# Query weights ahead of the second token block, and that block's layer norm beside the first unit's steps

## The edit

The loads of the first pair's query weights go ahead of the second token block. Block 1's layer norm, latent keys and their turn leave the stretch ahead of unit 0 and are placed among its steps; those of blocks 2 and 3 are placed anew, in the same pattern for all three blocks: mean after step 4k+1 (for block 1 after step 3), mean of squares after step 4k+2 (for block 1 right behind the mean), latent keys ahead of step 4k, their turn behind it. ScalarE takes a block's squared mean and root directly behind step 4k+3, and VectorE squares blocks 1 to 3 alone. The second pair's fold and queries move to steps 12 to 14. Six filler matmuls (`keep_busy`) stand where block 1's means stood.

```diff
...
-SQ_ACT = (1024, 2048, 0, 1024)
+SQ_ACT = 1024
...
-    MEAN1 = [M0, PS[1][:, 0:512], M0, M1]
-    MSQ1 = [M1, PS[1][:, 512:1024], M1, M0]
-    KEYS1 = [UA, UA, M0, M1]
-    TURN1 = [UB, UB, M0, M1]
+    MEAN1 = [M0, M0, M1, M0]
+    MSQ1 = [M1, M1, M0, M1]
+    KEYS1 = [UA, M0, M1, M0]
+    TURN1 = [UB, M0, M1, M0]
...
             e.dma_start(out=WKV, in_=wkv_d).then_inc(d_wkv, 16)
-            load_x(1)
             e.dma_start(out=WKU[:, 0:256], in_=wku_d[:, 0:256]).then_inc(d_wku, 16)
             e.dma_start(out=WQ[0], in_=wq_d[0]).then_inc(d_wq[0], 16)
             e.dma_start(out=WQ[1], in_=wq_d[1]).then_inc(d_wq[0], 16)
+            load_x(1)
             e.memset(kvt.rearrange("p (k c) -> p k c", c=192)[:, :, 64:128], 1.0).then_inc(g_init, 1)
             load_x(2)
             load_x(3)
...
-                if tb == 1:
-                    e.wait_ge(v_kv, 1)
-                if tb >= 2:
+                if tb > 0:
...
             def kv_turn(tb):
                 e.wait_ge(v_kv, tb + 1)
-                if tb == 1:
-                    e.wait_ge(v_kvt, 1)
...
             kv_turn(0)
-            first_mean(1)
-            first_mean_sq(1)
+            keep_busy(6)
             e.wait_ge(v_var, 1)
             e.wait_ge(a_msq, 1)
             e.wait_ge(v_mb, 1)
             fold_q(0)
-            kv(1)
             queries(0, PS[0][:, 0:512])
-            kv_turn(1)
 
 
             for h in range(NKC):
-                if h == 1:
-                    e.wait_ge(v_var, 2)
-                    e.wait_ge(v_mb, 2)
-                    e.wait_ge(a_msq, 2)
-                if h == 8:
-                    e.wait_ge(v_var, 3)
-                    first_mean(3)
-                    kv_turn(2)
+                if h in (4, 8, 12):
+                    kv(h // 4)
+                attend(0, h)
+                if h == 3:
+                    e.wait_ge(v_wat, 2)
+                    first_mean(1)
+                    first_mean_sq(1)
+                if h in (4, 8, 12):
+                    kv_turn(h // 4)
+                if h in (5, 9):
+                    e.wait_ge(v_var, (h + 3) // 4)
+                    first_mean((h + 3) // 4)
+                if h in (6, 10):
+                    e.wait_ge(v_kvt, (h + 2) // 4)
+                    first_mean_sq((h + 2) // 4)
                 if h == 12:
-                    kv(3)
-                    kv_turn(3)
-                attend(0, h)
-                if h in (1, 2):
-                    e.wait_ge(v_wat, 2)
-                    first_mean(2, 4 * h - 4, 4 * h)
-                if h in (3, 4):
-                    first_mean_sq(2, 4 * h - 12, 4 * h - 8)
-                if h in (6, 7):
-                    kv(2, 4 * h - 24, 4 * h - 20)
-                if h in (9, 10):
-                    e.wait_ge(v_kvt, 3)
-                    first_mean_sq(3, 4 * h - 36, 4 * h - 32)
-                if h == 13:
                     e.wait_ge(v_kvt, NTB)
                     e.wait_ge(v_var, NTB)
                     fold_q(1)
-                if h == 15:
-                    queries(1, M0)
+                if h in (13, 14):
+                    queries(1, M0, 4 * h - 52, 4 * h - 48)
...
             def square(tb):
                 e.wait_ge(d_xb[tb], 16)
-                if tb >= 2:
-                    e.wait_ge(p_sq, tb - 1)
-                n = SQ_ACT[tb]
-                e.activation(SQ1[tb % 2][:, 0:n], xh[:, tb * 4096:tb * 4096 + n], AF.Square).then_inc(a_sq, 1)
+                e.activation(SQ1[tb][:, 0:SQ_ACT], xh[:, 0:SQ_ACT], AF.Square).then_inc(a_sq, 1)
...
-            for tb in (0, 1):
-                square(tb)
-                square_mean(tb)
-                rstd(tb)
+            square(0)
+            square_mean(0)
+            rstd(0)
             for s in range(NKC):
                 expo(s)
-                if s == 3:
-                    square_mean(2)
-                if s == 6:
-                    rstd(2)
-                if s == 7:
-                    square(3)
-                if s == 8:
-                    square_mean(3)
-                if s == 11:
-                    rstd(3)
+                if s % 4 == 3 and s < NKC - 1:
+                    square_mean(s // 4 + 1)
+                    rstd(s // 4 + 1)
...
-                src = xh[:, tb * 4096 + SQ_ACT[tb]:(tb + 1) * 4096]
-                e.tensor_mul(SQ1[tb % 2][:, SQ_ACT[tb]:4096], src, src).then_inc(v_sq, 1)
+                lo = SQ_ACT if tb == 0 else 0
+                src = xh[:, tb * 4096 + lo:(tb + 1) * 4096]
+                e.tensor_mul(SQ1[tb % 2][:, lo:4096], src, src).then_inc(v_sq, 1)
...
             first_chain(0)
             kv(0)
             kv_turn(0)
-            square(1)
-            first_chain(1)
             fold_q(0)
-            kv(1)
             queries(0, PS[0][:, 0:512])
-            kv_turn(1)
-            square(2)
-            first_chain(2)
-            kv(2)
-            square(3)
-            kv_turn(2)
-            first_chain(3)
-            kv(3)
-            kv_turn(3)
+            for tb in range(1, NTB):
+                square(tb)
+                first_chain(tb)
+                kv(tb)
+                kv_turn(tb)
             fold_q(1)
             queries(1, M0)
...
```

More of the change, by code:

```diff
@@ L276, in first_mean_sq @@
             def first_mean_sq(tb, lo=0, hi=NCH):
-                e.wait_ge(a_sq, min(tb + 1, 2) + tb // 3)
+                e.wait_ge(a_sq, 1)
                 e.wait_ge(v_sq, tb + 1)
@@ L369, in values @@
                         if u == 0:
-                            e.wait_ge(v_kvt, max(kc // 4 + 1, 2))
+                            e.wait_ge(v_kvt, kc // 4 + 1)
                         elif kc == 0:
@@ L695, in _ @@
             gate_up(8)
-            e.wait_ge(a_sq, NTB - 1 + NCH)
+            e.wait_ge(a_sq, 1 + NCH)
             mean_sq(2 * NTB - 1, M1, SQ2)
```

## The program it belongs to

```python
def _layernorm(x, eps=1e-5):
    m = mean(x); v = var(x)
    return (x - m) / sqrt(v + eps)

def attn(x):
    q = (x @ Wq.T).reshape(b, t, 8, 256)
    kv = x @ Wkv_down.T                       # latent, 64 wide
    k = (kv @ Wk_up.T).reshape(b, t, 8, 256)
    v = (kv @ Wv_up.T).reshape(b, t, 8, 256)
    a = softmax(einsum('bqhd,bkhd->bhqk', q, k) / 16)
    return einsum('bhqk,bkhd->bqhd', a, v).reshape(b, t, 2048) @ Wo.T

def ffn(x):
    return (silu(x @ wg.T) * (x @ wu.T)) @ wd.T   # wg, wu, wd: integers / 127

x = x + attn(_layernorm(x))
x = x + ffn(_layernorm(x))
```

## Baseline

| what | value |
|---|---|
| time, median of 3 runs | 841.65 us (841.5 to 842.22) |
| the profiled execution's own time, and its span | 842.16 us; 840.6 us |
| TensorE busy | 813.9 us (97% of the span) |
| ScalarE busy; VectorE busy | 332.5 us; 318.0 us |
| exponential of one step (L747), 256 of them | mean 1028 ns |
| mean busy share of the DMA engines, each 5 us stretch from 10 to 60 us | 0.94 to 1.09 |
| `fold_q(0)`: 32 matmuls | 28.07 to 29.64 us |
| `kv(1)`: 16 matmuls | 29.56 to 32.60 us |
| granted TensorE clock, 25 to 30 us and 30 to 35 us | 0.85, 0.81 |
| granted TensorE clock, each 5 us stretch from 35 to 90 us | 1.00 |

### Its profile

One profiled execution on the slowest core, in us unless ns is written; L12 is line 12 of the kernel. 1 busy time (PEld: TensorE's weight loads), 2 busy tenths in 40 slices (PEclk: granted clock), 3 DMA queues, 4 the chain that ended last, 5 costly groups with the idle time before them and its releaser, 6 DMA issues.

```text
span 840.6 us, 14059 instructions; the slowest of 8 cores (838.0 to 840.6 us)
## 1 busy us (share of the span) xinstructions
PE 813.9 (97%) x4688; PEld 380.5 (45%) x4742; DVE 318.0 (38%) x405; ACT 332.5 (40%) x387; POOL 100.7 (12%) x153
## 2 busy tenths in 40 slices
PE   7799999999999999999999999999999999999998
PEld 3333335445545545444444444444444444444444
DVE  2645565545764665752222112222111222112222
ACT  2467889998998996231111110000111111110000
POOL 8000001310420332032010100000301010000000
PEclk9999999999999999999999999999999999999999
DMA  8999940000000003078222311000843131001223
GB/s 120 165 209 186 266 130 12 2 2 2 1 2 2 2 1 51 1 99 132 46 43 34 49 28 25 1 1 1 124 78 51 25 51 26 1 1 51 102 106 142
DMA packets 18880, 49.79 MB, mean 59 GB/s; under 512 B 1792, under 2 KB 2432, under 8 KB 17792
## 3 DMA queue, kind: packets, MB, share of 16 engines
q0 software_dynamic: 13824, 32.12, 24.6%
q1 hardware_dynamic: 4992, 16.78, 5.5%
HBM read 72.61 MB, written 8.39 MB: 96 GB/s over the span
## 4 chain that ended last, share of the span: by engine, by line
PE 93%; DMA 3%; issue 2%; ACT 1%; POOL 1%; DVE 0%; ACTq 0%; DVEq 0%; POOLq 0%
PE pm L718 19%; PE pu L379 14%; PE ps L641 13%; PE ps L646 13%; PE ps L355 8%; PE pu L646 7%; PE pu L641 7%; PE pm L418 4%; DMA xr<-wq 3%; PE pm L407 2%; ACT att L747 1%; PE pm L303 1%; PE pm L428 1%; PE pm L342 1%; PE pm L448 1%
## 5 line engine op out<-in xcount | busy, mean ns | idle before, releaser
L747 ACT ACTIVATE att<-ps 128x1024 bf16<-128x1024 f32 x256 | 250.3, 1028 | 40.5 <-PE ps L355 36.6
L718 PE MATMUL pm<-hid,att 128*128 128x512 bf16 x742 | 162.8, 379 | 0.7
L379 PE MATMUL pu<-att,kvt 64*128 64x512 bf16 x1024 | 156.5, 376 | 0.0
L778 ACT ACTIVATE kva<-ps 128x512 bf16<-128x512 f32 x64 | 38.0, 596 | 246.0 <-PE ps L641 246.0
L355 PE MATMUL ps<-att,kva 64*128 64x512 bf16 x512 | 108.8, 378 | 10.3 <-ACT att L747 3.2
L718 PEld LDWEIGHTS pm<-hid,att 128*128 128x128 bf16 x756 | 74.0, 98 | 89.2
L993 DVE SCALAR_TENSOR_TENSOR hid<-ps,kva 128x512 bf16<-128x512 f32 x64 | 44.1, 691 | 158.8 <-PE ps L646 158.8
L1033 DVE TENSOR_TENSOR xr<-pm,xr 128x512 f32<-128x512 f32 x63 | 43.6, 692 | 119.6 <-PE pm L718 119.6
L379 PEld LDWEIGHTS pu<-att,kvt 64*128 64x128 bf16 x1024 | 59.1, 93 | 44.7 <-issue 26.2
L355 PEld LDWEIGHTS ps<-att,kva 64*128 64x128 bf16 x512 | 31.6, 93 | 66.7 <-issue 52.1
L646 PE MATMUL ps<-xh,wat 128*128 128x512 bf16 x248 | 59.9, 379 | 0.4
(11 more groups left out here) (119 smaller groups left out, 694.2 us busy)
## 6 DMA issues: line engine op xcount, KB each, us to landing
xr<-x SPq DMA_DIRECT2D x4, 2048.0 KB, 14.3
out<-xr SPq DMA_DIRECT2D x7, 1024.0 KB, 4.5
att<-wd POOLq DMA_DIRECT2D x24, 256.0 KB, 12.2
xh<-x POOLq DMA_DIRECT2D x4, 1024.0 KB, 22.3
xr<-wq POOLq DMA_DIRECT2D x8, 512.0 KB, 40.3
hid<-wo POOLq DMA_DIRECT2D x8, 512.0 KB, 68.6
wgu<-wg POOLq DMA_DIRECT2D x12, 256.0 KB, 3.9
wgu<-wu POOLq DMA_DIRECT2D x12, 256.0 KB, 4.6
```

Of the source, the lines that this page charges most:

```text
L379: m = e.matmul((UA, UB)[hd], kvt[ROWS[r], kc * 192 + hd * 64:kc * 192 + hd * 64 + 128], PT[s % NP][ROWS[r], hd * 512:(hd + 1) * 512], star ...
L718: m = e.matmul((M0, M1)[i % 2], WD[:, c * 1024 + o * 128:c * 1024 + (o + 1) * 128], hid_at(c, tb), start=(c == 0), stop=(c == NHALF - 1))
L747: e.activation(PT[s % NP], PS[s % 2], AF.Exp, scale=SC_ATTN).then_inc(a_exp, 1)
L778: e.activation(SILU[n % 4], GU[n % 3][0], AF.Silu, scale=INV127).then_inc(a_silu, 1)
```

## Timing with the edit

The kernel now needs 1.2% more time.

| | before | after |
|---|---|---|
| median | 841.93 us | 852.0 us |
| ratio, 95% interval | | 1.0122 (1.0105 to 1.0140) |
| the profiled execution, and its slowest core's span | 842.16 us; 840.6 us (core 4) | 851.84 us; 850.2 us (core 7) |
| spans of the cores | 838.0 to 840.6 us | 845.8 to 850.2 us |

In the page after, the busy shares have changed little; ten microseconds are 1% of the span.

What follows compares the result with a forecast made beforehand. The kernel waits for a transfer up to the first scores, then unit 0's layer-norm chains bound it: scores 8.8 us earlier, three blocks 35.3 us, unit 1 5 to 6 us later; 847.0 us, 8 in 10 between 843.5 and 850.5.

Steps and rivals of the forecast that it cites:

- the chain in unit 0: Blocks 1 to 3 inside unit 0: squared mean only after the fourth exponential, then root; 12 us a block, 35.3 for three.
- the strongest way to the other side: Unit 0: ScalarE and TensorE overlap so well that a block costs 9.5 us; kernel 839.6 us; faster given 0.10.
- The sum: Per block in unit 0: 6.5 us to fourth scores, about 1.7 exponential and squared mean, 3.84 variance to next scores; 12 us.
- the low clock at the fold: Fold of the first pair's query weights, ahead of unit 0: the clock dip to 0.81 should go.
- first scores near 26.8, 8.8 us earlier: Start of unit 0: weights land near 21 us, fold starts near 22.5, block 1's latent keys no longer stand between.
- The price of block 1: First block inside unit 0: a little less than 12 us, since its values come later.

## Review

### Why the prediction was right in direction and wrong in size

The forecast was 847.0 us (843.5 to 850.5), slower; 852.0 us was measured, 10 us more than before where about 5 were forecast.

**The main cause.** The change starts the first unit of attention earlier but puts three layer norms into it as chains, and this costs more than the early start gains. On a core at full clock the first scores start 8.70 us earlier (26.88 for 35.58), and unit 0 takes 14.07 us longer (42.56 for 28.49): 5.51 us of added TensorE work and 8.56 us of TensorE without work. On the slowest core, which sets the time, 4.7 us more are added, most of them by a low TensorE clock (two means of eight matmuls take 3.57 and 3.33 us there, for 1.89), and unit 1 starts 10.06 us late (74.13 for 64.07). From there to the end both kernels take the same (776.1 and 776.5 us).

| slowest core of the profiled run | before | after | difference |
|---|---|---|---|
| first scores | 35.58 | 29.88 | -5.70 |
| steps 0 to 3 | 4.42 | 13.09 | +8.67 |
| steps 4 to 7 | 8.27 | 12.00 | +3.73 |
| steps 8 to 11 | 8.45 | 11.39 | +2.94 |
| steps 12 to 15 | 7.35 | 7.77 | +0.42 |
| unit 1 starts | 64.07 | 74.13 | +10.06 |

**Right: the chain in unit 0, for blocks 2 and 3.** It was argued that ScalarE takes a block's mean and root only behind the block's fourth exponential, so that each block costs about 12 us, 35.3 for three. A core at full clock took 11.45, 11.94 and 11.39, 34.78 together. With the links of blocks 2 and 3 placed one or two steps earlier at the same work, so that the root was done before the fourth step's scores, these took 9.57 and 9.41 us and the kernel 845.89 us. That shows order, not work, as the cause of 4.35 us. The 9.5 us a block that the forecast named as the strongest way to the other side was thus reached, but for two blocks and in another order.

The sum came out better than its terms. To the fourth scores 6.5 us were put, with 1.67 us for a mean, which is the time of a row of seven matmuls; eight take 1.89, and to the end of those scores blocks 2 and 3 took 7.11 and 6.45 us on the slowest core. From the variance to the next scores 3.84 us were put and 3.19 measured. For block 1 the reason given does not hold. Timeline of a core at full clock (4) of the changed kernel:

```profile
27.37 3.77 ACT L730 ACTIVATE att<-ps 128x1024 bf16<-128x1024 f32 x4 [7.55 <-PE ps L351]
...
32.69 0.60 ACT L718 ACTIVATE var<-pm 128x512 f32<-128x512 f32 x1 [1.55 <-DVE mb L797]
```

ScalarE was done with the fourth exponential at 31.14 us and then waited 1.55 us for VectorE's copy of block 1's mean, whose matmuls stand behind step 3. That block 1 took 11.45 us, near the forecast, is luck.

**Right: the low clock at the fold went.** The fold takes 1.10 us on all eight cores of the changed kernel, for 1.57 on the core of the page before.

**Right: the loads alone are no gain.** With the loads swapped alone, block 1's layer norm stands between the weights and the fold: 847.36 us. With the layer norms moved and the loads left as before: 855.53 us. Each half alone is slower than the kernel before, and so is the whole; within it the swap gains about 3.5 us.

**Wrong: "first scores near 26.8, 8.8 us earlier" for the core that sets the time.** The step took the one core of the profile page (core 4), whose first mean ran at full clock, for all eight, and so put the low clock ahead of and inside unit 0 at nothing. 26.88 us was measured on one core, but 29.88 on the slowest: 0.71 us because its first mean starts later (13.40 for 12.69), the other 2.3 us because TensorE stood at 1.2 GHz (granted clock 0.50) for that mean and some of what follows. The price of block 1, "a little less" than 12 us, was mis-sized in the same way: 13.09 for 11.45 us, since the mean behind the few scores of steps 0 to 3 again ran at 1.2 GHz (3.33 us for 1.89). Start and block 1 together (3.00 and 1.64 us between these two cores) make 4.64 of the 5.0 us by which the forecast fell short. Ten more filler matmuls ahead of the first tokens let every core start its scores by 27.45 us, and the kernel took 849.15. With blocks 2 and 3 reordered and fillers between the scores of steps 1 and 2 too, block 1's mean took 1.89 to 1.90 us on all cores, these ended within 1.1 us of each other, and the kernel took 843.88.

**Where this could have been read.** The low clock was there in the kernel before, on cores other than the page's. Timeline of its core 2:

```profile
12.57 3.57 PE L260 MATMUL pm<-xh,avg 128*128 128x512 bf16 x8 [2.88 <-DMA xh<-x]
...
27.81 1.09 PE L289 MATMUL pm<-xr 128*128 128x64 bf16 x32 [0.29 <-DMA xr<-wq]
...
33.72 0.39 PE L355 MATMUL ps<-att,kva 64*128 64x512 bf16 x2 [0.83 <-DVE att L885]
```

Its first mean takes 3.57 us, yet its scores start at 33.72, ahead of the 35.58 of core 4, the page's: the fold had to wait for the weights anyhow, and the lost time fell into that wait. It also kept the full clock through the fold and block 1's latent keys (1.09 and 1.92 us), which core 4, after 2.90 us of waiting for the weights, did not (1.57 and 3.04). With ten more fillers in the kernel before, the first mean ran at full clock on all cores, but four of them lost it at the fold or the keys behind it, and the time did not change (ratio 1.0004, 0.9994 to 1.0014). The change removed the wait and so laid bare what it had covered.

**What stays open.** In the best order tried, unit 1 still starts at 65.06 to 65.88 us, against 61.53 to 64.07 before. Steps 0 to 3, with block 1's layer norm behind them, take 11.6 to 11.7 us there, for 4.42 on the slowest core before; an order for block 1 itself was not tried. A low clock also came in steps 12 to 15 on one core of the changed kernel (9.29 us for 7.77, granted clock 0.64 from 66 to 70 us); what brings it to one core and not to another is not shown.

### What to carry to other kernels

A wait that is to be removed may cover other losses: before pricing the gain, look in every core's trace for what it absorbs, since the slowest core sets the time and need not be the core on the page. When a producer chain moves beside its consumer, price it from the consumer's step back (exponential, squared mean, variance, root, product), and issue each link at least one step ahead of the last step that it can hide behind. An earlier start is worth only what the chain behind it does not give back.

### What the runs showed of the hardware that was not expected

In steps 0 to 3 cores with the same program and nearly the same spacing of scores were granted different clocks: in the changed kernel with ten more filler matmuls ahead of the first tokens, core 1 (first scores at 26.86 us) spent 11.46 us on those steps and core 2 (27.11 us) 12.95, its mean behind them taking 3.29 us for 1.89; the granted clock was 1.00 on both through the scores, and 0.54 in core 2's mean. Seven filler matmuls between the scores (with blocks 2 and 3 reordered as well) removed the difference on all eight cores: none took longer than 11.71 us. So in this kernel a stretch of sparse matmuls costs some cores of one run and not others, and the median of a kernel whose chain runs through it follows the unlucky core.
